# One full-width scan a state in an eight-core Mamba decoder layer, with two buffers each for decays and transposed states

## The edit

Each state is scanned by one instruction over all four chunks, in the first of its two slots. `da` has two buffers of four chunks (two banks each) for three of two chunks; `ht` has two banks for three. ScalarE still issues the decays by pairs of chunks, three slots ahead, and signals once a state.

```diff
-                DA, HT, FR = 3, 3, 2
-                da = pb(s2, "da", [P, DA, 2, T])
+                DA, HT, FR = 2, 2, 2
+                da = pb(s2, "da", [P, DA, EC, T])
...
-                            at = PAIRS * m + p
-                            if at >= DA:
-                                act.wait_ge(scanned, at - DA + 1)
-                            for t0 in range(2):
-                                c = 2 * p + t0
-                                last = act.activation(da[:, at % DA, t0, t0:], delta[:, s % 2, c, t0:], ACT.Exp,
+                            if p == 0 and m >= DA:
+                                act.wait_ge(scanned, m - DA + 1)
+                            for c in (2 * p, 2 * p + 1):
+                                t = min(c, 1)
+                                last = act.activation(da[:, m % DA, c, t:], delta[:, s % 2, c, t:], ACT.Exp,
                                                       scale=neg_a[:, c, n:n + 1])
-                            last.then_inc(da_done, 1)
+                            if p == PAIRS - 1:
+                                last.then_inc(da_done, 1)
...
-                                early = SLOTS * w + q + DA
+                                early = SLOTS * w + q + PAIRS * DA - 1
...
                         def transposes(m, j):
-                            pe.wait_ge(scanned, PAIRS * (m + 1))
+                            pe.wait_ge(scanned, m + 1)
...
-                        def scan(m, p):
+                        def scan(m):
...
-                            dve.wait_ge(da_done, PAIRS * m + p + 1)
-                            h = flat(hb[:, m % HB, pair(p), :])
-                            dve.tensor_tensor_scan(h, flat(da[:, (PAIRS * m + p) % DA]), h, 0.0, ALU.mult, ALU.add).then_inc(scanned, 1)
+                            dve.wait_ge(da_done, m + 1)
+                            h = flat(hb[:, m % HB])
+                            dve.tensor_tensor_scan(h, flat(da[:, m % DA]), h, 0.0, ALU.mult, ALU.add).then_inc(scanned, 1)
...
-                                    scan(m, p)
+                                    if p == 0:
+                                        scan(m)
                                     if p == 0 and q and w % HALVES == 0:
                                         save(m - 1)
                                     if p == 1 and w % HALVES and (m + 1) % N:
                                         fold(m + 1)
```

More of the change, by code:

```diff
@@ L759, in save @@
                                 dve.wait_ge(carried, s // HALVES)
-                            dve.wait_ge(scanned, PAIRS * (m + 1))
+                            dve.wait_ge(scanned, m + 1)
                             dve.tensor_copy(state[:, :, n], hb[:, m % HB, :, T - 1]).then_inc(saved, 1)
@@ L800, in _ @@
                         dve.memset(xs[:, :, 0:PAD], 0.0)
-                        dve.memset(da[:, :, 1, 0:1], 0.0).then_inc(consts, 1)
+                        dve.memset(da[:, :, 1:EC, 0:1], 0.0).then_inc(consts, 1)
                         for w in range(-1, STAGES + 1):
```

## What the kernel has to compute

```python
def _mamba_block(u, W_in, conv_w, conv_b, W_x, W_dt, b_dt, A_log, Dp, W_out):
    xs, z = split(u @ W_in)
    xc = silu(causal_depthwise_conv(xs) + conv_b)
    dt, Bm, Cm = split(xc @ W_x)
    delta = softplus(dt @ W_dt + b_dt)
    dA = exp(delta[..., None] * -exp(A_log))            # L x ED x N
    dBx = delta[..., None] * Bm[:, :, None, :] * xc[..., None]
    # h[t] = dA[t] * h[t-1] + dBx[t]
    _, h = lax.associative_scan(comb, (dA, dBx), axis=1)
    y = einsum('blen,bln->ble', h, Cm) + Dp * xc
    return (y * silu(z)) @ W_out
for _ in range(6):
    x = 2 * x + _mamba_block(_rmsnorm(x, rms_w), ...)
```

## Baseline

| | |
|---|---|
| time, median of 3 runs | 1059.73 us (1059.46 to 1061.42) |
| span of the profiled execution (slowest core) | 1062.5 us |
| cores, die 0 / die 1 (median span) | 1058.2 / 1051.2 us |
| granted TensorE clock, die 0 / die 1 | 0.811 / 0.822 |
| VectorE busy | 921.5 us (87%) x1254 |
| TensorE matmul busy | 770.7 us (73%) x3644 |
| ScalarE busy | 546.0 us (51%) x1154 |
| POOL busy | 546.3 us (51%) x264 |
| scans, L753 | 461.1 us, x384, 1208 ns each |
| saves L761 and folds L743, 128x4 | 73.1 and 57.8 us, x96 each |

### One profiled run, no edit

How to read it: one execution, slowest core, us unless ns; L and a number is a source line. 1 busy time by engine, 2 the same in 40 slices (tenths; PEclk the granted TensorE clock), 3 DMA queues, 4 the chain that set the end, 5 groups by cost and what they waited for, 6 DMA issues and landing times. The chain is left out here.

```text
span 1062.5 us, 11934 instructions; the slowest of 8 cores (1048.6 to 1062.5 us)
## 1 busy us (share of the span) xinstructions
PE 770.7 (73%) x3644; PEld 593.6 (56%) x3644; DVE 921.5 (87%) x1254; ACT 546.0 (51%) x1154; POOL 546.3 (51%) x264
## 2 busy tenths in 40 slices
PE   1848668778587787687785876776878766577968
PEld 0636556566575665575655655655657555363435
DVE  4189999999999999989999999999999999955442
ACT  3456546656467465366564564662665544513220
POOL 2095555754745856556647549456566575410000
PEclk9959689798798896887986997977979857566569
DMA  6110200203002002003011002020020110000000
GB/s 143 35 55 1 91 0 2 90 1 90 1 1 90 2 1 90 1 1 91 1 65 26 1 11 80 1 81 0 1 80 1 31 51 0 1 25 1 0 1 20
DMA packets 19330, 33.47 MB, mean 32 GB/s; under 512 B 7362, under 2 KB 12802, under 8 KB 19268
## 3 DMA queue, kind: packets, MB, share of 16 engines
q1 hardware_dynamic: 17392, 32.67, 10.2%
q10 hardware_dynamic: 1876, 0.05, 0.1%
HBM read 31.99 MB, written 0.72 MB: 31 GB/s over the span
## 5 line engine op out<-in xcount | busy, mean ns | idle before, releaser
L674 POOL TENSOR_TENSOR hb<-dx,b_all 128x1024 f32<-128x1024 f32 x192 | 448.9, 2354 | 185.3 <-PE ht L579 148.9
L475 ACT ACTIVATE da<-delta,neg_a 128x256 f32<-128x256 f32 (+1 forms) x768 | 330.6, 467 | 279.8 <-DVE hb L753 279.2
L753 DVE TENSOR_TENSOR_SCAN hb<-da,hb 128x512 f32<-128x512 f32 x384 | 461.1, 1208 | 5.6 <-POOL hb L674 3.9
L579 PE MATMUL ht<-ident,hb 128*128 128x128 f32 x1536 | 278.5, 326 | 174.8 <-DVE hb L753 141.3
L579 PEld LDWEIGHTS ht<-ident,hb 128*128 128x128 f32 x1536 | 218.2, 168 | 228.4 <-DVE hb L753 179.2
L775 DVE SCALAR_TENSOR_TENSOR acc<-ht,c_tok,acc 128x512 f32<-128x512 f32 x288 | 210.1, 730 | 10.6 <-PE ht L579 10.5
L529 PE MATMUL fr<-sq,w_in 128*128 128x256 f32 x384 | 100.8, 409 | 26.0 <-DVE xc L714 19.8
L662 POOL TENSOR_TENSOR dx<-delta,xc 128x512 f32<-128x512 f32 x24 | 30.6, 1275 | 139.1 <-DVE delta L722 139.1
L529 PEld LDWEIGHTS fr<-sq,w_in 128*128 128x128 f32 x384 | 75.0, 206 | 43.2 <-DVE xc L714 24.1
L541 PE MATMUL fr<-xs,conv_diag 128*128 128x256 f32 x384 | 91.0, 379 | 0.0
L689 POOL TENSOR_TENSOR acc_p<-acc_p,scaled 128x1024 f32<-128x1024 f32 x24 | 56.4, 2349 | 53.0 <-ACT scaled L492 53.0
(11 more groups left out here) (160 smaller groups left out, 771.9 us busy)
## 6 DMA issues: line engine op xcount, KB each, us to landing
b_all<-b_dram SPq DMA_DIRECT2D x48, 512.0 KB, 6.7
w_in<-in_L_attn_W_in SPq DMA_DIRECT2D x1, 1024.0 KB, 8.1
w_int<-in_L_ffn_w_gate SPq DMA_DIRECT2D x3, 256.0 KB, 7.3
w_int<-in_L_ffn_w_up SPq DMA_DIRECT2D x3, 256.0 KB, 6.9
w_int<-in_L_ffn_w_down SPq DMA_DIRECT2D x3, 256.0 KB, 10.1
x_nat<-in_x SPq DMA_DIRECT2D x1, 512.0 KB, 4.0
w_out<-in_L_attn_W_out SPq DMA_DIRECT2D x1, 512.0 KB, 10.8
v<-in_ctx SPq DMA_DIRECT2D x4, 128.0 KB, 9.3
```

What stands on the lines that cost most here:

```text
L475: last = act.activation(da[:, at % DA, t0, t0:], delta[:, s % 2, c, t0:], ACT.Exp, scale=neg_a[:, c, n:n + 1])
L579: last = pe.transpose(ht[:, (JB * m + j) % HT, c * P:(c + 1) * P], hb[:, m % HB, c, j * P:(j + 1) * P], ident[:])
L674: pool.tensor_tensor(hb[:, m % HB], dx[:, s % 2], b_all[:, s % 2, m % N, :].unsqueeze(1).broadcast_to([P, EC, T]), ALU.mult).then_inc(dbx_ ...
L753: dve.tensor_tensor_scan(h, flat(da[:, (PAIRS * m + p) % DA]), h, 0.0, ALU.mult, ALU.add).then_inc(scanned, 1)
```

## Expected

VectorE, nearly always busy in the scan stages, was taken to set the end. Terms -12 +12 +18 -12 +17 +24 -24 gave 23 us, written as 1080 us, then 1076 us for slack counted twice; range 1040 to 1102.

## On the chip

The edit cost 11.7% of the run time.

The changed kernel took 1185.62 us, median of 4 runs (1180.41 to 1187.1), against 1060.58 us before: 125 us more, a ratio of 1.1171 with a 95% interval of 1.1148 to 1.1194. The forecast was 1076 us, range 1040 to 1102. Each ratio is to the kernel before as measured again beside that run (medians 1065.52 and 1068.87 us beside the experiments) and leaves out executions in which one die ran at a lower clock, so the medians beside a ratio need not give it to the last digit.

What follows compares the result with a forecast made beforehand.

Steps and rivals of the forecast that it cites:

- The strongest rival: Banks and decays have slack enough, fold collisions vanish, only the scan saving stays: 36 us off, 1024 us; faster given 0.27.
- The banks: TensorE: a state's second transpose waits for the sum after the next scan, front matmuls queue behind: 17 us lost.
- The scan instruction: VectorE: 192 of 384 scans go, each instruction priced at 0.06 us: about 12 us won.
- The order: VectorE, between residual of slot 8 and u of slot 9: idle grows 1.13 us, over 11 fronts 12 us lost.
- Decays of state 13: Second-half decays from ScalarE, needed in slot 26 instead of 27: some 1.6 us more idle, 18 us lost in all.
- Waits for g: VectorE, slot 20: waits for g get 1.13 us easier, 12 us won back.
- Collisions: Pool multiply starts later: even-stage saves wait, 24 us lost; odd-stage folds meet it less, some 24 us won.

## Review

### Why the prediction was wrong

The direction was right and the size was not: 23 us were summed, 16 forecast, 125 measured. (1059.7 and 23 make 1083, not the 1080 written, and the step from there to 1076 rests on no row.) The strongest rival, that banks and decays have slack enough, is out as well: neither had.

The main cause is the third transposed-state bank. Taken away alone from the kernel before, with scans and decay buffers left, it cost 6.4% (1132.5 us). With two banks the second transpose of each state waits until the previous state's sum has been taken, which stands behind the next scan. The transposes waited for that sum 20.9 us before, 202.2 us with the bank alone taken away and 258.2 us after the change. As some of this had been waits for the scan before, the better measure is TensorE's whole idle time ahead of the transposes: 174.8, 242.5 and 296.2 us. TensorE takes its work in program order, so the projections behind that transpose wait too.

- **The banks: with two, matmuls of the next stage queue behind the blocked transpose by 2 to 3 us, counted as 1 to 2 us a stage, 17 us.** This is the step that failed. The mechanism was named, and sized at a quarter of what the bank alone costs, about 68 us (6.4% of 1060.6; 72 by the medians). Two things were left out. First, the output projection in slot 7 is in the same queue and has no slack: the residual (VectorE adds the block's output to its input) needs it one slot later, and its wait went from 3.6 to 36.1 us. With the projection moved ahead of the blocked transpose in the changed kernel that wait fell to 3.0 us and the ratio from 1.1171 to 1.0816, some 32 us back. Second, TensorE's clock: behind waits of 2.4 to 2.9 us it was granted 0.59 to 0.75 of full speed over eleven output projections, so a mix of its two levels and in ten of the eleven mostly 1.2, not 2.4 GHz, where before six of the eleven had 1.00 and five 0.68. The output projections took 68.5 us in all instead of 52.6; in one odd stage, 6.07 us instead of 3.62. The Trainium skill, page "TensorE: Matmul & The Clock Gate", section "What's actually happening", has a gate that sets the array's clock by how busy it has recently been. The trace agrees in direction, 0.59 behind a wait of 2.81 us against 1.00 behind one of 1.43; but one of 0.97 us before was followed by 0.68, so the single wait ahead does not decide it.
- **The scan instruction: a 128x1024 scan advances VectorE by 2.20 us, so 192 of them give 12 us back.** The price was right: 2.19 us from the start of one to the next instruction. What was missed is that one wide scan doesn't begin before all four chunks' decays are there. With the scan split in two again and all else as changed, waits for decays were 11.0 us instead of 42.3, and the kernel took 1166.7 us instead of 1185.6. The merge, meant here as a gain of 12 us, was a net loss of some 19, with two banks and this order in place; with the sum moved ahead of the scan the wide scan's waits for decays were only 6.9 us, so this loss too leans on TensorE being late.
- **The order: the idle time before u, the input of the next projections, grows by 1.13 us a front, 12 us.** Nearly right, 15.6 us: from 13.5 to 29.1 us, and to 28.2 us with the order alone changed, a kernel that lost 2.4%.
- **Decays of state 13, wanted a slot earlier by the scan of slot 26: 1.6 us more idle a stage, 18 us.** Its own figures, 6.3 and 4.2 us after g, are 2.1 us apart, and the rest of the way to 1.6 is not worked out. Measured were eleven waits of 0.5 to 0.9 us, 9.3 us in all, half of the term, and with the order alone changed all waits for decays came to 1.9 us. The larger wait was elsewhere and in no term: up to 2.5 us, 26.0 us in eleven waits, at the scan of slot 14, where ScalarE had itself been waiting for input projections that TensorE finished late. With the bank alone taken away that scan waited 11.1 us, where before it did not wait. With the sum moved ahead of the scan, so that TensorE was held less, waits for decays fell to 6.9 us with the same buffers.
- **Waits for g, the gate that ScalarE makes from an input projection, get easier, 12 us back.** Wrong: they went from 7.0 to 8.8 us. There was little to give back, and ScalarE waited longer for the projection it is made from (24.9 us before, 56.9 after).
- **Collisions of the 128x4 copies and adds that carry the state over with the pool multiply: 24 us lost in saves, 24 won in folds.** Saves grew by 11.0 us (73.1 to 84.1) and folds moved by 0.5 us (57.8 to 57.3). Both sizes were off; the sum had nothing for the pair and 10.5 us were lost. With the bank alone taken away the folds grew by 18.2 us, to 76.0.

The parts fit: 6.4% for the bank and 2.4% for the order, each alone; 9.6% with both; 11.7% with the wide scan as well. How much of the bank's share is the queue and how much the lower clock was not measured apart. The output projections took 15.9 us longer and the residual waited 32.5 us longer, so by estimate up to half of that wait can be the clock's; what lowers the clock is argued from the waits ahead and not shown by a run of its own. The moved projection accounts for some 32 us; the rest of the bank's share is read from the traces' waits and was not taken back one by one.

### What to carry to other kernels

When a change trades away a buffer, find on the consumer's program order what now stands between the release and the next use, then list everything behind the blocked instruction in the producer's in-order queue, not only the next item; the work with the least slack to its own consumer sets the price, and a wait on TensorE may be paid twice, once as idle time and, as the granted clocks here suggest, once in its clock. Merging two instructions into one also merges their waits: here 0.06 us an instruction was won and 31 us of decays that arrive in pairs were lost. A gap that recurs at the same slots of every stage on an engine that should be full can mean too few buffers; the Trainium skill says so on the page "Perfetto Trace Analysis", section "Optimization Strategy", and here, with a buffer fewer, the residual waited in all 12 stages after, once before.

### What the runs showed of the hardware

- Doubling the width of a scan from 128x512 to 128x1024 doubled its cost but for about 0.06 us: two steps of 1.13 us before, one of 2.19 us after; its own duration went from 1207 to 2278 ns (medians).
- The granted TensorE clock over the same matmuls differs with the kernel around them. Over the first eleven output projections it was 1.00 six times and 0.68 five times before, and 0.59 to 0.75 each time after, behind waits of 2.4 to 2.9 us. A matmul of theirs took 379 ns (median) before and 631 ns after. With the projection ahead of the long wait it was 1.00 nine times and 0.77 twice (core 5), and the median 379 ns again.
- Decay buffers of two banks written by ScalarE and read by two scans ran no slower than three of one bank: 1166.71 and 1166.87 us.
